# Moving the input's transposes behind the scores, spreading the pad stores, and sharing out copies in a fused attention and expert kernel

**Profiler page.** How to read it: one execution, slowest core, us unless ns; L and a number is a source line. 1 busy time by engine, 2 the same in 40 slices (tenths; PEclk the granted TensorE clock), 3 DMA queues, 4 the chain that set the end, 5 groups by cost and what they waited for, 6 DMA issues and landing times.

```text
span 511.9 us, 9140 instructions
## 1 busy us (share of the span) xinstructions
PE 438.1 (86%) x2833; PEld 376.1 (73%) x2833; DVE 318.0 (62%) x872; ACT 194.2 (38%) x374; POOL 155.8 (30%) x161
## 2 busy tenths in 40 slices
PE   5889999998999988999968879788488899999925
PEld 2568777896677966678957769688388799999913
DVE  6845777457965568686686677873233445555526
ACT  4060624515327234136127335333233344444413
POOL 1021000010314320223326823355345544444410
PEclk9689889999799999799979899998888999999965
DMA  7090100001000002000003101122222222222149
GB/s 210 0 302 2 42 1 1 1 2 41 17 16 23 23 11 74 21 21 23 12 12 110 40 16 38 44 59 73 80 54 63 64 53 65 64 64 64 43 156 353
DMA packets 23621, 30.20 MB, mean 59 GB/s; under 512 B 5074, under 2 KB 16978, under 8 KB 23448
## 3 DMA queue, kind: packets, MB, share of 16 engines
q1 hardware_dynamic: 19256, 20.63, 13.2%
q0 software_dynamic: 4320, 8.99, 5.2%
HBM read 17.44 MB, written 12.16 MB: 58 GB/s over the span
## 4 chain that ended last, share of the span: by engine, by line
PE 60%; DVE 19%; issue 8%; ACT 5%; DMA 3%; SPq 2%; another core or an unknown queue 2%; POOL 0%; DVEq 0%; POOLq 0%; ACTq 0%
PE bank_c L390 24%; PE bank_s L390 21%; PE bank_a L390 6%; PE bank_c L703 3%; DVE values_sb L1030 2%; DVE probs_sb L1402 1%; DVE qk_hi_sb L1358 1%; DVE row_max_sb L965 1%; PE bank_a L570 1%; DMA probs_sb<-y_dram 1%; DVE lnT_lo_sb L1196 1%; ACT probs_sb L799 1%; PE bank_c L463 1%; DVE row_max_sb L1305 1%
## 5 line engine op out<-in xcount | busy, mean ns | idle before, releaser
L1469 POOL DMA_INDIRECT y_dram<-probs_sb x71 | 68.1, 960 | 95.3 <-ACT probs_sb L903 92.8
L1427 POOL DMA_INDIRECT xs_dram<-ln_rows_sb,slots_sb x64 | 66.8, 1043 | 96.0 <-ACT values_sb L842 54.0
L390 PE MATMUL bank_c<-v_ext_sb,probs_sb 128*128 128x129 f32 x512 | 62.3, 278 | 4.7 <-issue 3.5
L390 PEld LDWEIGHTS bank_c<-v_ext_sb,probs_sb 128*128 128x128 f32 x512 | 60.3, 193 | 7.2 <-issue 5.4
L842 ACT ACTIVATE values_sb<-bank_s,g_head_sb 128x1024 fp32r<-128x1024 f32 x32 | 35.4, 1114 | 77.9 <-PE bank_s L390 65.1
L390 PE MATMUL bank_c<-values_sb,wp_hi_sb 128*128 128x256 f32 x256 | 54.8, 293 | 0.0
L390 PE MATMUL bank_s<-probs_sb,lnT_hi_sb 128*128 x142 | 53.0, 373 | 2.0 <-DVE lnT_lo_sb L1196 1.2
L1419 POOL TENSOR_TENSOR rstd_sb<-var_eps_sb,minus_half_sb 128x4 f32<-128x4 f32 x16 | 16.5, 1030 | 111.8 <-DVE var_eps_sb L996 111.8
L390 PEld LDWEIGHTS bank_c<-values_sb,wp_hi_sb 128*128 128x128 f32 x256 | 43.3, 194 | 5.7 <-issue 4.8
L390 PE MATMUL bank_s<-w_rest_sb,lnT_hi_sb 128*128 x142 | 46.7, 329 | 0.0
L390 PE MATMUL bank_s<-probs_sb,lnT_lo_sb 128*128 x142 | 46.7, 329 | 0.0
(11 more groups left out here) (195 smaller groups left out, 897.1 us busy)
## 6 DMA issues: line engine op xcount, KB each, us to landing
probs_sb<-xs_dram SPq DMA_DIRECT2D x71, 66.0 KB
probs_sb<-y_dram SPq DMA_DIRECT2D x16, 256.0 KB, 6.3
w_rest_sb<-in_w_dram SPq DMA_DIRECT2D x1, 2728.0 KB, 13.9
xc_sb<-in_x_dram SPq DMA_DIRECT2D x4, 512.0 KB, 3.3
y_dram<-probs_sb POOLq DMA_INDIRECT x71
xs_dram<-ln_rows_sb,slots_sb POOLq DMA_INDIRECT x64
xs_dram<-pads_sb SPq DMA_DIRECT2D x1, 528.0 KB, 7.2
xs_dram<-pads_sb SPq DMA_DIRECT2D x8, 66.0 KB
```

Source lines behind the costliest of these rows:

```text
L390: return nc.tensor.matmul(bank, lhsT, rhs, start=start, stop=stop)
L1427: G.indirect_dma_start(xs_dram, bass.IndirectOffsetOnAxis(ap=slots[:, i, k:k + 1], axis=0), ln2x(i)[:, k // TILES, k % TILES, :], None).th ...
L1469: G.indirect_dma_start(y_dram, bass.IndirectOffsetOnAxis(ap=x_rows[k][:, C:C + 1].bitcast(I32), axis=0), y_rows[k], None).then_inc(scatter ...
```

**Starting point.**

| What | us |
|---|---|
| median of 3 runs | 515.05 |
| lowest, highest | 510.92, 515.53 |
| the profiled execution, its own time | 513.75 |
| its span in the trace | 511.9 |

**Computes.**

```python
q, k, v = Wq@x+bq, Wk@x+bk, Wv@x+bv
x = gamma[0] * (v @ softmax(q @ k / 4).T) + x

h = layernorm(t) @ qkv_w + qkv_b
t = t + linear_attention(h, lunchbox) @ proj_w + proj_b

probs = softmax(layernorm(t) @ router_w.T)
top2 of 8 experts per token, gates normalised
t = t + sum(gate_e * (silu(l @ w1[e].T) * (l @ w3[e].T)) @ w2[e].T)
```

**Modification.** It has these parts; the arithmetic stays as it is.

- **Part 1, middle and border.** `project_xt(i + 1)` moves from behind `project_qk` to the very end of TensorE's part, behind the last scores. Its copy `keep_xt` moves behind ScalarE's exponentials, and the next load of an image waits for it. `project_v` is cut in halves that stand on both sides of `rank`. ScalarE runs `stack_sums` ahead of `gate_exps`. `weigh_values(i, 0)` waits for each exponential in turn and not for all at its start.
- **Part 2, last image.** VectorE runs `keep_outT(3, 0)` ahead of the 2.99 us pass `split_w13(1)`. `turn_x(0)` and `turn_x(1)` move ahead in the last projection, and tile 0 (first products and `turn_x(2)`) runs inside it.
- **Part 3, routing beside the tiles.** `keep_hiddenT` of tiles 0 to 3 and 7 to 16 is made by ScalarE (`copy_hiddenT`). The pieces of the routing stand up to three tiles later, and each table is cut in two (`table_rows`, `table_experts`). The two copies of the last image's norm rows (`copy_ln2`) go from ScalarE to GpSimd.
- **Part 4, pads.** The eight pad stores follow the row loads of tiles 17 to 24, one each, with a register load each in place of one for four.

```diff
-    PADS_AT = 20
+    PADS_AT = 17
+    TURNED_BY_ACT = [*range(4), *range(7, 17)]
...
-                if turn == 0 and j == PADS_AT:
-                    place_pads()
+                        if 0 <= first + j + n - PADS_AT < EXPERTS:
+                            place_pad(first + j + n - PADS_AT)
...
             def weigh_values(i, n):
-                if n == 0:
-                    for s in S:
-                        pe.wait_ge(s.drained, s.after(i, "scores", TILES // 2 - 1))
...
                 for m in range(TILES):
+                    if n == (2 if i == 0 else 0):
+                        pe.wait_ge(S[m % 2].drained, S[m % 2].after(i, "scores", m // 2))
...
                     project_qk(i + 1)
-                    project_xt(i + 1)
                 turn_ln1(i, 0)
+                if not last:
+                    project_v(i + 1, 0)
                 if not first:
                     rank(i - 1)
                 turn_ln1(i, 1)
                 if not last:
-                    project_v(i + 1)
+                    project_v(i + 1, 1)
...
-                    if last and k in (4, 7):
-                        turn_x(k // 7, k // 7)
+                    if last and k in (1, 3):
+                        turn_x(k // 2, k // 2)
+                    if last and k == 5:
+                        pe.wait_ge(w13_low, 2)
+                        tile(0)
+                if not last:
+                    project_xt(i + 1)
...
-                    gate_exps(i - 1)
                 if not last:
                     stack_sums(i + 1)
-                    keep_xt(i + 1)
+                if not first:
+                    gate_exps(i - 1)
                 keep_ln1T(i)
                 keep_head_values(i)
                 if not last:
                     max_rows(i + 1)
                     for m in range(TILES):
                         exps(i + 1, m)
+                    keep_xt(i + 1)
...
+            def copy_hiddenT(t, k):
+                act.wait_ge(hidden_turned, t + 1)
+                at_least(act, y_ready, t - 1)
+                nc.scalar.copy(hiddenT[k % 2][0:CHUNK], bank_c[0][0:CHUNK, 0:3 * P].rearrange("p (k n) -> p k n", n=P)).then_inc(hiddenT_ready, 1)
...
                 if last:
+                    keep_outT(i, 0)
                     split_w13(1)
-                    keep_outT(i, 0)
...
                 if last:
+                    low_part(0, 0)
                     linear_attended(i, 0)
-                    low_part(0, 0)
                     low_part(1, 1)
+                    tile(0)
                     keep_outT(i, 1)
+                    norm2(i, 0)
...
+                if t in (1, 2):
+                    copy_ln2(t - 1)
```

More of the change, by code:

```diff
@@ L237, in order_a @@
                     order += next_image(i + 1)
-                    order += [("turned", i, 0)] * (h == 0)
+                    order += [("turned", i, 0)] * (h == 0) + [("xt", i + 1, 0)]
             if h == 0:
@@ new lines, in tile @@
+            def tile(t):
+                for turn, (first, tiles) in enumerate(PASSES):
+                    if first <= t < first + tiles and (t - first) % SLOTS8 == 0:
+                        load_experts(turn, (t - first) // SLOTS8)
+                hidden13(t, t % SLOTS8, experts[t])
+                if t + 2 < FFN_TILES:
+                    turn_x(t + 2, (t + 2) % SLOTS8)
+                if t >= 1:
+                    turn_hidden(t - 1, (t - 1) % SLOTS8)
+                if t >= 2:
+                    result(t - 2, (t - 2) % SLOTS8, experts[t - 2])
```

230 lines of the change are left out of this document (114 added, 116 removed).

**Estimate beforehand.** TensorE, busy 86%, was taken to set the end, so its waits could be won: 6.7 + 0 + 4.9 + 4.7 + 6.3 = 22.6 us, taking the execution from 513.75 to 491.1 us, range 482 to 503.

**Effect.** The edit saved 3.7% of the run time.

| | before | after |
|---|---|---|
| median, us | 512.99 (4 runs, 510.36 to 515.53) | 497.67 (4 runs, 491.96 to 500.98) |
| ratio, 95% interval | 1 | 0.963 [0.957, 0.968] |
| profiled execution, us | 513.75 | 500.98 |

What follows compares the result with a forecast made beforehand.

Steps and rivals of the forecast that it cites:

- Middle, 6.7 us: Projection to first head in each image's part: shorter waits win 3.5, 2.1 and 1.1 us for images 2, 1, 0.
- Border, 0: Between last scores and weighing: eight moved transposes, twice 0.66 us, fill TensorE's idle 1.16 us, so nothing is won.
- Entry, 4.9 us: Last image into the tiles: 2.43 + 1.4 + 1.05 us won, bounds 2.4 and 6; `turn_x(2)` may wait for VectorE.
- The 1.4 us for the clock: Head 7's three pairs, behind the 2.43 us wait: 1.4 of some 2.9 us counted as lost to the fallen clock.
- Routing tiles, 4.7 us: Sixteen tiles beside the last image's routing: relieving VectorE removes 4.7 of 6.1 us TensorE idle; bounds 0 and 6.1.
- Pads, 6.3 us: Tiles 22 to 24: spreading the pad stores removes 6.3 of 8.4 us lost around the gather wait.
- SyncE didn't fall behind: Rival for tiles 17 to 24: pad stores make SyncE late for each gather, returning 6.3 us, 497.4 us; chance 0.17.
- GpSimd's copies: Norm copies beside the tiles, 1.2 us each; rival: they exclude VectorE for up to 2.4 us, 493.5 us, chance 0.06.
- that sign: The whole prediction is wrong if TensorE's clock falls in the tiles where it was 1.00.
- the slower rival: Tiles and heads: more even waits keep 1.2 GHz, 1.28 us per tile; no gain from 18 tiles, 523 us at 25; chance 0.05.

Runs made afterwards that it cites:

- b_pads: Kernel before with only the pad stores changed, one per tile from tile 17; 512.19 us, ratio 0.9955 [0.992, 0.999].
- a_entry_clear: Kernel after with GpSimd's last six row scatters of image 2 moved from the last projection into tiles 3 to 8; 490.38 us, ratio to before 0.958.
- b_part1: Kernel before with only x turned behind the scores, ScalarE's new order in the middle and the weighing's finer wait; 504.88 us, ratio 0.980 [0.977, 0.984].

**Why the forecast was right in size and partly wrong in its terms.**

The waits on which part 1 was priced were read rightly, and they are the surest part of the gain. That the whole came near the sum is luck in part: the terms for parts 3 and 4 were too large, that for the border too small, and the clock went both ways.

- **Middle, 6.7 us.** Right in size: 3.40, 1.89 and 0.91 us against 3.5, 2.1 and 1.1. The chain norm, transposes, copy, head was the one that ended last. But image 2's 9.96 us were read as waits alone, and 1.5 of them were half clock; against b_pads, with the same code at full clock, 1.9 us are won there.
- **Border, 0.** Off by 0.4 us each, 1.3 in all. The working took the idle 1.16 us and the moved transposes as equal; the eight transposes overlap to 0.9 us from start to start (163.34 to 164.22), so less was added than twice 0.66. Nor did it price the clock behind the waits: part 1 alone is worth 10 us, of which 7.5 are in the middles (6.2) and borders (1.3), 1.5 of these being the clock in image 2's middle, and 1.7 us more the clock in image 0's heads.
- **Entry, 4.9 us.** The wait of 2.43 us is gone, as forecast, and tile 0 starts inside the projection. What was late next was named wrongly: not `turn_x` but the signal for tile 0's products. The entry stretch got 0.5 us shorter: tile 0 starts 5.2 us earlier behind the first head, and tile 2 follows it 4.7 us later. The 1.4 us for the clock were not won either, as after has 9.6 us of half clock ahead of tile 0 and before 6.4. In a_entry_clear the stretch is 5.1 us shorter than in before, near the 4.9, but 1.5 of these are a clock that fell less and not the edit.
- **Routing tiles, 4.7 us.** Wrong in size: "VectorE is busy 35.85 of these 45 us" was taken for the reason of all the idle time. 5.6 us left VectorE, and TensorE's waits for it fell by 2.1 us only; the tiles from 1 to 17 took 47.0 us where 40.4 was forecast, 6.9 of them between tiles 1 and 2, and from tile 2 on they took 1.7 us less than in before. Undoing the copies cost nothing that the times tell. The term left out what was new here, late updates at tiles 0 and 1 and the half clock behind them. In before's own stretch the clock was 1.00 and only two `silu` late (1.5 us at tile 13, 0.5 at tile 16), so they don't explain its idle time.
- **Pads, 6.3 us.** Wrong in size: 2.3 us alone, nothing that is seen once the rest was in. The gap was read right, but it was summed as if no other wait lay under it.
- **Rivals.** SyncE didn't fall behind. GpSimd's copies took 0.63 us each (I had 1.2), and VectorE was held for it once, off the path (below). The clock did fall in tiles where it had been 1.00, to 0.93. The prediction had called itself wrong as a whole in that case, and that sign was too sharp: it is 0.07 x 46.9 = 3.3 us, far from the 18 tiles of the slower rival, and behind a stop of its own and not for the reason that rival gives.

The sum held since part 1 was worth 3.4 us more than its term, and parts 3 and 4 less than theirs. Parts 2 and 3 together are what is left of after's 19 us beyond part 1's 10 and part 4's 0 to 2: 7 to 9 us. Against b_part1, after has 5.5 us less in tiles 17 to 25 (part 4 by itself gives 3.5 there), 2.1 in tiles 2 to 17 and 0.8 in the entry, but 1.8 more in tiles 25 to 37. Which of VectorE's order, its finer pieces and the norm copies brings them was not tried one by one, and stays open.

**What to carry to other kernels.**

Price a wait on the critical engine by what ends last there, and then look whether another wait lies under it: two stalls that overlap are worth the longer one, once. A high busy share of a neighbour doesn't tell how much of the idle time it causes; sum the waits that end with it, and follow the other idle rows to the late event. Where one engine issues indirect DMAs, look for rows of them beside products that are waited for one by one; room between them shortened the stops here, though no kernel made of that was surely faster than after. And look at the clock behind each stop of TensorE: it may be paid again there.
